# First attention of a two-layer decoder: the output product of a batch ahead of its value products in the fourth slot

## What was changed

For a batch beside which a new one is worked (`new`), `tail_of_batch_before` in slot 3, which is the output product with its waits, stands ahead of `values`. In the drain it stays behind.

```diff
                     if has_unit(p, 2):
                         turn(b, p, 1)
+                    if new and p == 3 and has_unit(p, 8):
+                        tail_of_batch_before(b, p, new)
                     if has_unit(p, 3):
                         values(b, p)
                     if not new and 1 <= p < 3:
                         project_context(p - 1)
-                    if p == 3 and has_unit(p, 8):
+                    if not new and p == 3:
                         tail_of_batch_before(b, p, new)
```

## The computation

```python
def _L0_attn_ref(x, Wq, Wk, Wv, Wo, bo):
    scale = DH ** (-0.5)
    q = (x @ Wq).reshape(b, n, H, DH)
    k = (x @ Wk).reshape(b, n, H, DH)
    v = (x @ Wv).reshape(b, n, H, DH)
    ...
    scores = jnp.einsum('bihd,bjhd->bhij', q, k) * scale + bias[None]
    scores = jnp.where(causal[None, None], scores, jnp.float32(-1e+30))
    attn = jax.nn.softmax(scores, axis=-1)
    out = jnp.einsum('bhij,bjhd->bihd', attn, v).reshape(b, n, H * DH)
    return out @ Wo + bo

x = x + _L0_attn_ref(_layernorm(x, axis=-1), ...)
```

## The kernel as it stood

| what | before |
|---|---|
| median of 3 runs | 1511.18 us (1511.11 to 1512.75) |
| profiled execution, its own time | 1517.07 us |
| span of its trace | 1515.2 us |
| TensorE matmuls busy | 1421.6 us, 94% of the span |
| VectorE busy | 1082.4 us, 71% |
| ScalarE busy | 1004.2 us, 66% |
| output product, line 379 | x512 records, first at 54.8 us, last at 547.8 us |

### One profiled run, no edit

One profiled execution on the slowest core, in us unless ns is written; L12 is line 12 of the kernel. 1 busy time (PEld: TensorE's weight loads), 2 busy tenths in 40 slices (PEclk: granted clock), 3 DMA queues, 4 the chain that ended last, 5 costly groups with the idle time before them and its releaser, 6 DMA issues. The chain is left out here.

```text
span 1515.2 us, 36260 instructions
## 1 busy us (share of the span) xinstructions
PE 1421.6 (94%) x11683; PEld 1110.3 (73%) x11683; DVE 1082.4 (71%) x3623; ACT 1004.2 (66%) x2667; POOL 501.4 (33%) x860
## 2 busy tenths in 40 slices
PE   7999999999999977798999997999999979999998
PEld 5777777777777754467999975777777747776797
DVE  6777777777767747574666655999999955774665
ACT  6888778888877835525666655777777745663454
POOL 4333323333333325503333323333333114541133
PEclk9999999999999989688999997999999988997999
DMA  7000000000000031101111120000000000000001
GB/s 225 2 2 1 2 2 2 2 2 2 2 2 2 2 139 57 45 13 36 46 50 47 46 72 20 16 16 16 16 16 16 2 1 1 2 1 2 7 21 28
DMA packets 34013, 37.08 MB, mean 24 GB/s; under 512 B 5440, under 2 KB 29504, under 8 KB 32944
## 3 DMA queue, kind: packets, MB, share of 16 engines
q1 hardware_dynamic: 29520, 26.02, 5.3%
q0 software_dynamic: 4320, 8.86, 2.3%
HBM read 26.01 MB, written 8.85 MB: 23 GB/s over the span
## 5 line engine op out<-in xcount | busy, mean ns | idle before, releaser
L672 POOL TENSOR_SCALAR a_prob<-a_prob,a_inv 128x128 f32<-128x128 f32 (+1 forms) x256 | 126.4, 504 | 332.2 <-DVE a_inv L548 332.2
L475 ACT ACTIVATE a_prob<-a_psS,a_low 128x128 f32<-128x128 f32 (+1 forms) x512 | 209.3, 428 | 0.9 <-DVE a_low L538 0.9
L538 DVE CUSTOM_DVE_ANT_0 a_psS<-a_psS,a_bias 128x128 f32<-128x128 f32 (+1 forms) x512 | 167.5, 388 | 36.3 <-ACT a_prob L475 27.8
L1952 DVE TENSOR_REDUCE a_low<-a_psS 128x2 f32<-128x512 f32 x256 | 169.9, 685 | 15.2 <-PE a_psS L1627 13.6
L466 ACT COPY a_probT<-a_psT 128x384 f32<-128x384 f32 x256 | 123.2, 481 | 86.7 <-PE a_psT L369 84.3
L1858 ACT ACTIVATE a_probT<-a_psZ 128x512 f32<-128x512 f32 x256 | 139.0, 595 | 28.2 <-PE a_psZ L1627 24.2
L369 PE MATMUL a_psT<-ident,a_prob 128*128 128x128 f32 x768 | 132.4, 281 | 3.8 <-ACT a_probT L466 1.8
L1364 POOL DMA_INDIRECT ring_rows<-rows_dram,source x71 | 67.3, 948 | 173.5 <-PE e_psX L1451 121.9
L323 PE MATMUL a_psS<-a_qk 64*128 64x128 f32 (+1 forms) x1024 | 119.6, 352 | 1.2 <-ACT a_qk L458 1.2
L369 PEld LDWEIGHTS a_psT<-ident,a_prob 128*128 128x128 f32 x768 | 84.4, 140 | 44.3 <-issue 38.4
L359 PE MATMUL a_psO<-a_probT,a_v 128*64 128x256 f32 (+1 forms) x1024 | 111.5, 339 | 0.0
(11 more groups left out here) (380 smaller groups left out, 4147.7 us busy)
## 6 DMA issues: line engine op xcount, KB each, us to landing
sorted_out<-ctx SPq DMA_DIRECT2D x71, 64.0 KB, 1.6
in_lo<-in_gate_up SPq DMA_DIRECT2D x4, 1024.0 KB, 7.9
x<-in_x SPq DMA_DIRECT2D x8, 256.0 KB, 6.8
down<-in_down SPq DMA_DIRECT2D x1, 2048.0 KB, 15.1
rows_dram<-rows SPq DMA_DIRECT2D x8, 256.0 KB, 2.2
out<-x SPq DMA_DIRECT2D x8, 256.0 KB, 2.3
ring_rows<-rows_dram,source POOLq DMA_INDIRECT x71, 2.7
cw<-in_count_wide SPq DMA_DIRECT2D x1, 1024.0 KB, 4.8
```

The lines of the kernel that those rows point to most:

```text
L475: nc.scalar.activation(prob[:, 2 * (p % 4) + k, lo:hi], psS[:, u, lo:hi], ACT.Exp, bias=low[:, u, i:i + 1], scale=-1.0, accum_out=total[:, ...
L538: nc.vector.tensor_tensor_reduce(psS[:, u, lo:hi], psS[:, u, lo:hi], bias0[:, 2 * p + k, lo:hi], 1.0, LEAST, ALU.add, ALU.min, low[:, u, i ...
L672: nc.gpsimd.tensor_scalar(w, w, inv[:, 2 * (q % 2) + 1, i:i + 1], 1.0, ALU.mult, ALU.mult).then_inc(norm_done[1], 1)
L1952: v.tensor_reduce(low[:, n % 2, :, :].rearrange("p i (h r) -> p h i r", h=4)[:, k, :, SHIFT], psS[:, (4 * n + k) % 3, :].rearrange("p (i s ...
```

## Expected

The prediction took TensorE to bound the first attention: 15 batches x 0.80 = 12 us of idle time, less 1.5 us absorbed, gives 10.5 us more and 1521.7 us, with a range of 1517 to 1525.

## Measured

Slower: a run takes 0.77% more time than it did.

The kernel took 1523.27 us (median of 6 runs) against 1511.41 us before (median of 6): slower, by a ratio of 1.0077 with a 95% interval of 1.0059 to 1.0095. The profiled execution took 1528.51 us, with a span of 1526.7 us.

What follows compares the result with a forecast made beforehand.

Steps and rivals of the forecast that it cites:

- TensorE bounds the first attention: First attention, 88 to 520 us: TensorE busy 429.51 of 432.00 us, so whatever is added between its instructions should lengthen the kernel.
- the value products were filler: Fourth slot of a batch: the eight value products, from 285.57, are what TensorE does while waiting for VectorE's copy of V.
- the copy does not come earlier: VectorE's copy of V, 285.83 to 286.25, hangs on scores, row minima and normalisation ahead of the edit, so keeps its time.
- The price of 0.80 us a batch: TensorE idle from 285.57 to 286.37, so next scores start 0.80 us later; 15 batches x 0.80 = 12 us.
- let the output start where it did: Output product in the fourth slot: still starts at about 286.37, with the value products following it.
- the 0.17 us that the prediction read as waiting: Before the output product at 286.37 in the kernel before: 0.17 us taken as waiting for VectorE's copy of V.
- VectorE gains nothing in the slot: VectorE's addition of the output starts when it did; its copy of the value result waits for products ending about 291.0.
- the absorption: Later TensorE waits in a batch, 0.35 us each at transposes, take up 0.1 us a batch, 1.5 us in all.
- the 10.5 us forecast: Whole kernel: net slowdown over fifteen batches, 12 - 1.5 = 10.5 us, giving 1521.7 us.

## Looking back

### Why the prediction was right in sign and size, and where one step missed

The kernel became slower by 11.9 us (1523.27 against 1511.41), because TensorE now stands idle 0.68 us in each of 15 batches (10.1 us in all), waiting for VectorE's copy of V before it may write the output product into the same PSUM tile. Before, the eight value products stood between the second transposes and the output and filled that time. A batch is worked in eight slots, one for each pair of heads; the output product stands in slot 3, and that slot grew from 7.31 to 8.05 us. This is shown, not only argued: with the new order kept and the output product written to a PSUM place that needs no wait for the copy, 15 batches took 487.5 us, against 500.5 us in the changed kernel and 489.3 us before; with the new order and the shared tile kept but the copy moved 0.5 us earlier (0.20 us instead of 0.70 us after the start of the second transposes), they took 493.8 us, with slot 3 at 7.57 us.

- That TensorE bounds the first attention held. In a part of it TensorE was idle 2.49 us in 432 us before and 11.23 us in 441.3 us after, at a granted clock of 1.00 in both.
- That the value products were filler, and that the copy does not come earlier, held. The output began 286.37 - 282.83 = 3.54 us after the start of its slot in the kernel before and 291.89 - 288.41 = 3.48 us in the kernel after. The waiting output holds back the value products behind it: they start at 295.65. The Trainium skill, TensorE: Matmul & The Clock Gate, section Step-by-step: what each phase is for, says that matmuls stay in program order and only weight loads are pulled ahead; by that rule the value products cannot pass the output, and the trace agrees: the output starts at 291.89 and they start 3.76 us later.
- The price of 0.80 us a batch, 12 us in all, was close: the slot grew by 0.74 us, and 15 batches by 11.2 us, 0.75 us a batch. The prediction let the output start where it did; it starts 0.06 us earlier in its slot, 0.05 us after the copy's end (291.84 to 291.89), where before it started 0.12 us after (286.25 to 286.37). Before, the output stood behind the value products and the copy was already done, so the 0.17 us that the prediction read as waiting was no wait of the matmuls: with the order before and an output that needs no wait for the copy, the same 0.17 us gap stood in the row of weight loads, and slot 3 took the same 7.31 us.
- That VectorE gains nothing in the slot held: its addition of the output began 290.25 - 282.83 = 7.42 us after the start of the slot before and 295.76 - 288.41 = 7.35 us after, and its copy of the value result began 291.05 - 282.83 = 8.22 us after the start of the slot before and 296.64 - 288.41 = 8.23 us after.
- The step that missed is the absorption, that later waits of TensorE would take up part of the delay: "transposes waited 4.6 us in 13 cases for normalised rows, 0.35 us each; I take 0.1 us a batch". Nothing was absorbed. The same 4.6 us in 13 cases stand in the trace after, and the four slots behind the changed one are as long as before.
- That the 10.5 us forecast came so near to the 11.2 us of the 15 batches owes something to luck: the price was 0.05 us a batch too high and the absorption 0.1 us too high, and the two partly cancel.

The scores of its pair of heads start a slot. In the kernel before, slot 4 started at 290.14, and then slots 5, 6, 7 and the next slot 0 (start us, length us, engine, line, operation):

```profile
293.68 0.93 PE L323 MATMUL a_psS<-a_qk 64*128 64x128 f32 x8
...
297.20 0.93 PE L323 MATMUL a_psS<-a_qk 64*128 64x128 f32 x8
...
301.27 0.93 PE L323 MATMUL a_psS<-a_qk 64*128 64x128 f32 x8
302.12 0.55 PE L369 MATMUL a_psT<-ident,a_prob 128*128 128x128 f32 x3
...
305.27 0.93 PE L323 MATMUL a_psS<-a_qk 64*128 64x128 f32 x8
```

In the kernel after, slot 4 starts at 296.46:

```profile
299.99 0.93 PE L323 MATMUL a_psS<-a_qk 64*128 64x128 f32 x8
...
303.52 0.93 PE L323 MATMUL a_psS<-a_qk 64*128 64x128 f32 x8
...
307.58 0.93 PE L323 MATMUL a_psS<-a_qk 64*128 64x128 f32 x8
...
311.58 0.93 PE L323 MATMUL a_psS<-a_qk 64*128 64x128 f32 x8
```

The differences are 3.54, 3.52, 4.07 and 4.00 us before, and 3.53, 3.53, 4.06 and 4.00 us after. Why there was no slack is seen in the weight loads of the kernel before, at the first transposes of slots 7 and 0:

```profile
302.12 0.31 PEld L369 LDWEIGHTS a_psT<-ident,a_prob 128*128 128x128 f32 x3 [0.33 <-DVE a_prob L552]
...
306.12 0.31 PEld L369 LDWEIGHTS a_psT<-ident,a_prob 128*128 128x128 f32 x3 [0.33 <-issue]
```

Both gaps are 0.33 us; one is booked to VectorE and the other to issue. And both are gaps of the row of weight loads alone: the scores of slot 7 run from 301.27 to 302.20 in the PE row, and the transposes begin at 302.12, so the matmuls never paused there. Such a gap had no delay to take up. Over all, TensorE's matmuls were idle 2.49 us in the 432 us before, under 0.2 us a batch. The time that did become free behind the output lies on VectorE, which is not the bottleneck. Its wait before it splits the next batch's rows went from one case of 0.5 us (before, first) to 14 cases of 6.8 us together (after); total us, times, longest:

```profile
DVE a_next_lo L625 <- issue: 0.5, 1, 0.5
```

```profile
DVE a_next_lo L627 <- issue: 6.8, 14, 0.8
```

The kernel with the new order and an output that needs no wait for the copy has the same 6.8 us in 14 cases, without the loss, so this wait goes with the new order and costs nothing.

### What to carry to other kernels

An instruction that waits for nothing new, standing ahead of one that does, is filler: before such a pair is swapped on the bounding engine, compare the end of the awaited copy with the moment at which the waiting instruction would then be reached, here 0.7 us later, and multiply by the times. Two orders that cost the same with separate tiles can differ by 11 us with a shared one, so the remedy is a place of its own for the product, which took away the whole loss here, or an earlier copy, which took away 6.7 of the 11.2 us. Do not count on later waits to absorb a delay before the matmul row itself shows a pause there.

### What the runs showed of the hardware

A gap in the row of weight loads need not be an idle TensorE. With the order before and the output free of the copy of V, the weight loads had the same 0.17 us gap ahead of the output, now booked as issue, and 15 batches took 489.4 us against 489.3 us.

With no wait between them, the order of transposes, output, value products and scores took 4.79 us from the second transposes to the next scores in one batch (the kernel with the new order and the output in a place of its own), and transposes, value products, output and scores took 290.14 - 285.15 = 4.99 us in the kernel before; 15 batches took 1.8 us less. Of the 0.20 us, 0.10 us lies between the transposes and what follows them (284.62 - 284.30 = 0.32 us to the output, against 0.42 us to the value products), and 0.10 us between the start of the output and the next product (288.29 - 284.62 = 3.67 us, against 290.14 - 286.37 = 3.77 us). In the changed kernel, with the same order but the shared tile, that second distance is 3.76 us. So the order alone does not explain the 0.20 us; what does was not tried.
